# A second y tile begun by ScalarE at state 8, pieces placed anew, and W1's low parts made in two spells

## The edit

A tuple `BEGIN = (0, 8)` names the states whose product ScalarE writes. `y_t` gets one tile for each of them. VectorE leaves out the addition of state 8; states 1 to 7 and 9 to 15 are all added into the first tile. `turn_back` transposes both tiles into the same PSUM sum, so it has 8 more products. Pieces of all engines move by a unit or two. GpSimd makes the low parts of W1's first block, waits for the token split, and then makes the other three blocks; VectorE's split of W2 waits for parts of them instead of for all.

```diff
+BEGIN = (0, 8)
-        y_t = sb("y_t", [P, 2, TS, HT * P])
+        y_t = sb("y_t", [P, 2, len(BEGIN), TS, HT * P])
...
                 for tile in range(2):
                     for ts in range(TS):
-                        mm = pe.matmul(dst[:, tile * T + ts * P:tile * T + ts * P + P],
-                                       y_t[:, half, ts, (2 * pair + tile) * P:(2 * pair + tile + 1) * P], ident[:, :],
-                                       start=False, stop=tile == 1 and ts == TS - 1)
+                        for i in range(len(BEGIN)):
+                            mm = pe.matmul(dst[:, tile * T + ts * P:tile * T + ts * P + P],
+                                           y_t[:, half, i, ts, (2 * pair + tile) * P:(2 * pair + tile + 1) * P],
+                                           ident[:, :], start=False,
+                                           stop=tile == 1 and ts == TS - 1 and i == len(BEGIN) - 1)
...
+                n = BEGIN[i]
+                g = k * UNITS + STATES * half + n
                 for ts in range(TS):
                     act.wait_ge(h_turned, g * TS + ts + 1)
-                    act.activation(y_t[:, half, ts, :], h_tok[:, ts, :], ACT.Copy,
-                                   scale=c_tok[:, k % 2, ts, 0:1]).then_inc(y_begun, 1)
+                    act.activation(y_t[:, half, i, ts, :], h_tok[:, ts, :], ACT.Copy,
+                                   scale=c_tok[:, k % 2, ts, n:n + 1]).then_inc(y_begun, 1)
...
-                        if unit >= LAG and (unit - LAG) % STATES:
+                        if unit >= LAG and (unit - LAG) % STATES not in BEGIN:
                             add_y(k, unit - LAG)
...
+                    elif unit == 10:
+                        if scans:
+                            first_y(k, 0, 1)
...
+                    elif unit == 26:
+                        if scans:
+                            first_y(k, 1, 1)
...
+            for kt in range(KT):
+                low_w1(0, kt)
+            pool.wait_ge(tok_split, KT)
+            for kt in range(KT):
+                for block_ in range(1, KT):
+                    low_w1(block_, kt)
...
-                    pe.wait_ge(w1_split, f + KT)
+                    pe.wait_ge(w1_split, KT if f == 0 else KT * (KT - 1) + 1 + f // KT)
...
+                dve.wait_ge(w1_split, KT + (KT - 1) * (f // KT + 1))
                 dve.tensor_copy(w2_hi[:, f, :], slot).then_inc(split_hi, 1)
...
-            dve.wait_ge(w1_split, FT)
             split_w2(0)
```

More of the change, by code:

```diff
@@ L188, in carries, with begun @@
             return c - c // CPB
+        def begun(g):
+            return g // STATES * len(BEGIN) + sum(n <= g % STATES for n in BEGIN)
         def added(g):
-            return g - g // STATES
+            return g + 1 - begun(g)
         def wait_y(eng, g, ts):
@@ L197, in wait_y @@
                 return
-            if g % STATES == 0:
-                eng.wait_ge(y_begun, g // STATES * TS + ts + 1)
+            if g % STATES in BEGIN:
+                eng.wait_ge(y_begun, (begun(g) - 1) * TS + ts + 1)
             else:
@@ L379, in _ @@
                 inject(0, unit)
-                if unit == 6:
+                if unit == 4:
+                    keep_tail(1)
                     make_du(0, 1)
-                elif unit == 8:
+                elif unit == 9:
                     add_tap(1, 0, 0)
+                elif unit == 10:
+                    add_tap(1, 0, 1)
                 elif unit == 11:
-                    add_tap(1, 0, 1)
-                elif unit == 12:
                     add_tap(1, 0, 2)
-                elif unit == 13:
                     add_tap(1, 1, 0)
@@ L416, in _ @@
                         inject(k, unit)
-                    if unit == 1:
+                    if unit == 3:
                         if scans and not first_of_image(k):
                             first_decay(k, 1)
-                    elif unit == 6:
+                    elif unit == 4:
+                        if prepare:
+                            keep_tail(k + 1)
                         if scans:
                             make_du(k, 1)
-                    elif unit == 8:
+                    elif unit == 9:
                         if prepare:
                             add_tap(k + 1, 0, 0)
+                    elif unit == 10:
+                        if late:
+                            sum_tokens(k - 2)
+                        if prepare:
+                            add_tap(k + 1, 0, 1)
                     elif unit == 11:
                         if prepare:
-                            add_tap(k + 1, 0, 1)
-                    elif unit == 12:
-                        if prepare:
                             add_tap(k + 1, 0, 2)
-                    elif unit == 13:
-                        if prepare:
                             add_tap(k + 1, 1, 0)
@@ L440, in _ @@
                             make_carry(k, 1)
+                    elif unit == 16:
                         if prepare:
                             add_tap(k + 1, 1, 2)
-                    elif unit == 18:
-                        if prepare:
                             add_tap(k + 1, 2, 0)
-                        if late:
-                            sum_tokens(k - 2)
                     elif unit == 19:
@@ L456, in _ @@
                             add_tap(k + 1, 3, 2)
-                        if normalize:
-                            keep_tail(k + 2)
                     elif unit == 26:
+                        if prepare and not first_of_image(k + 1):
+                            first_decay(k + 1, 0)
+                    elif unit == 27:
                         if prepare:
                             make_du(k + 1, 0)
-                    elif unit == 27:
-                        if prepare and not first_of_image(k + 1):
-                            first_decay(k + 1, 0)
                     elif unit == 30:
@@ L548, in turn_back @@
                 pe.wait_ge(y_added, added(c * UNITS + STATES * (half + 1) - 1) * TS)
+                pe.wait_ge(y_begun, (2 * c + half + 1) * len(BEGIN) * TS)
                 for tile in range(2):
                     for ts in range(TS):
-                        mm = pe.matmul(dst[:, tile * T + ts * P:tile * T + ts * P + P],
-                                       y_t[:, half, ts, (2 * pair + tile) * P:(2 * pair + tile + 1) * P], ident[:, :],
-                                       start=False, stop=tile == 1 and ts == TS - 1)
+                        for i in range(len(BEGIN)):
[3 more added lines that the diff above has]
+                                           stop=tile == 1 and ts == TS - 1 and i == len(BEGIN) - 1)
                 mm.then_inc(ring_mm, 1)
@@ L658, in _ @@
                     x_proj(1, 0)
+                elif unit == 21:
                     x_proj(1, 1)
@@ L666, in _ @@
                     turn_c(1)
+                    in_tile(1, 12, 0)
                 elif unit == 25:
-                    in_tile(1, 12, 0)
+                    in_tile(1, 12, 1)
                 elif unit == 26:
-                    in_tile(1, 12, 1)
                     in_tile(1, 13, 0)
+                    in_tile(1, 13, 1)
                 elif unit == 27:
-                    in_tile(1, 13, 1)
                     token_mean(2, VAR1, sq)
@@ L743, in _ @@
                             out_tile(k - 1, 2, 0)
+                    elif unit == 12:
+                        if finish:
                             out_tile(k - 1, 2, 1)
-                    elif unit == 12:
+                            out_tile(k - 1, 2, 2)
+                    elif unit == 13:
                         if prepare:
@@ L748, in _ @@
                             in_tile(k + 1, 7, 1)
-                    elif unit == 13:
                         if finish:
-                            out_tile(k - 1, 2, 2)
                             out_tile(k - 1, 2, 3)
+                    elif unit == 14:
+                        if finish:
                             out_tile(k - 1, 3, 0)
-                    elif unit == 14:
+                    elif unit == 15:
                         if finish:
@@ L956, in decay, with first_y @@
                 last.then_inc(da_ready, 1)
-            def first_y(k, half):
-                if half == 0:
+            def first_y(k, half, i):
+                if half == 0 and i == 0:
                     act.wait_ge(*was_read(k, TURN_C))
-                if k:
+                if k and i == 0:
                     act.wait_ge(ring_mm, made(k - 1, TB3 if half else TB1))
-                g = k * UNITS + STATES * half
+                n = BEGIN[i]
+                g = k * UNITS + STATES * half + n
                 for ts in range(TS):
                     act.wait_ge(h_turned, g * TS + ts + 1)
-                    act.activation(y_t[:, half, ts, :], h_tok[:, ts, :], ACT.Copy,
-                                   scale=c_tok[:, k % 2, ts, 0:1]).then_inc(y_begun, 1)
```

(119 more changed lines are left out.)

71 lines of the change are left out of this document (28 added, 43 removed).

## What the kernel has to compute

```
h = exp(delta * A) * h + (delta * u) * B_t      # for each of 1024 channels and 16 states
y = sum over the 16 states of h * C_t           # then y + u * D, times silu(z), times out_proj
...
h = gelu(x @ W1[e] + b1[e]);  out = sum over e of w[e] * (h @ W2[e] + b2[e])
```

## Baseline

| | |
|---|---|
| median of three runs | 5303.12 us (5300.42 to 5303.28) |
| profiled execution, its span | 5301.86 us, 5300.1 us |
| granted TensorE clock, mean | 0.965 |
| busy TensorE, VectorE, ScalarE, GpSimd | 4696.6, 4105.3, 3424.4, 3392.9 us |
| scans on VectorE | 1024 of 2272 ns |
| y additions on VectorE | 1920 of 727 ns |

### Its profile

How to read it: one execution, slowest core, us unless ns; L and a number is a source line. 1 busy time by engine, 2 the same in 40 slices (tenths; PEclk the granted TensorE clock), 3 DMA queues, 4 the chain that set the end, 5 groups by cost and what they waited for, 6 DMA issues and landing times. The chain is left out here.

```text
span 5300.1 us, 72259 instructions
## 1 busy us (share of the span) xinstructions
PE 4696.6 (89%) x24243; PEld 3862.7 (73%) x24243; DVE 4105.3 (77%) x4002; ACT 3424.4 (65%) x6963; POOL 3392.9 (64%) x3845
## 2 busy tenths in 40 slices
PE   7888888888888888888888888888689999999999
PEld 5777767676777777676767776767568888888887
DVE  5999999999999999999999999999942221212121
ACT  7887888888878888888788888887522222222222
POOL 6988998999889888998899899988610000000000
PEclk8999999999999999999999999999789999999999
DMA  2111111111111111111111111111221010101010
GB/s 94 49 53 51 62 57 53 53 56 53 53 51 60 59 53 52 56 52 53 52 57 61 54 51 54 55 53 49 74 76 48 24 48 24 48 25 48 24 48 16
DMA packets 139305, 272.40 MB, mean 51 GB/s; under 512 B 12561, under 2 KB 46225, under 8 KB 138546
## 3 DMA queue, kind: packets, MB, share of 16 engines
q1 hardware_dynamic: 138936, 267.77, 15.7%
HBM read 216.86 MB, written 50.86 MB: 51 GB/s over the span
## 5 line engine op out<-in xcount | busy, mean ns | idle before, releaser
L355 POOL TENSOR_TENSOR dbh<-du,b_rep 128x1020 f32<-128x1020 f32 x1024 | 2411.7, 2355 | 121.2 <-PE h_tok L537 111.9
L1192 DVE TENSOR_TENSOR_SCAN dbh<-da,dbh 128x1024 f32<-128x1024 f32 x1024 | 2324.2, 2272 | 6.2 <-ACT da L954 6.2
L954 ACT ACTIVATE da<-delta,neg_a 128x255 f32<-128x255 f32 x4096 | 1700.4, 463 | 580.2 <-DVE dbh L1192 579.0
L537 PE MATMUL h_tok<-ident,dbh 128*128 128x128 f32 x8192 | 1201.1, 286 | 475.1 <-DVE y_t L1203 404.4
L537 PEld LDWEIGHTS h_tok<-ident,dbh 128*128 128x128 f32 x8192 | 939.1, 145 | 784.3 <-DVE dbh L1192 608.0
L1203 DVE SCALAR_TENSOR_TENSOR y_t<-h_tok,c_tok,y_t 128x512 f32<-128x512 f32 x1920 | 1323.2, 727 | 10.3 <-PE h_tok L537 8.8
L500 PE MATMUL ring<-xn,w_big 128*128 128x256 f32 x4096 | 1051.0, 397 | 31.4 <-ACT zs L902 26.8
L1556 DVE SCALAR_TENSOR_TENSOR g_lo<-g,wf,g_hi 128x512 fp32r<-128x512 f32 x256 | 192.3, 751 | 1070.2 <-ACT g_hi L1518 1070.2
L500 PEld LDWEIGHTS ring<-xn,w_big 128*128 128x128 f32 x4096 | 770.6, 199 | 152.2 <-ACT zs L902 34.3
L1514 ACT ACTIVATE g<-h_ps,early 128x512 f32<-128x512 f32 x256 | 176.1, 688 | 1014.9 <-PE h_ps L1462 1014.9
L319 POOL TENSOR_TENSOR cv<-cv,taps 128x512 f32<-128x512 f32 x384 | 489.1, 1274 | 41.5 <-ACT taps L884 26.5
(11 more groups left out here) (119 smaller groups left out, 4696.3 us busy)
## 6 DMA issues: line engine op xcount, KB each, us to landing
b_rep<-b_scr SPq DMA_DIRECT2D x512, 256.0 KB, 3.2
x_t<-in_x SPq DMA_DIRECT2D x32, 512.0 KB, 4.6
x<-in_x SPq DMA_DIRECT2D x32, 512.0 KB, 4.6
x_scr<-x SPq DMA_DIRECT2D x32, 512.0 KB, 4.3
tn_scr<-d SPq DMA_DIRECT2D x32, 512.0 KB, 3.7
tn<-tn_scr SPq DMA_DIRECT2D x32, 512.0 KB, 6.4
x2t<-x_scr SPq DMA_DIRECT2D x32, 512.0 KB, 5.4
out<-x2t SPq DMA_DIRECT2D x16, 1024.0 KB, 5.1
```

What stands on the lines that cost most here:

```text
L355: pool.tensor_tensor(slot[:, :, 1:T], du[:, half, :, 1:T], rep, ALU.mult)
L537: mm = pe.transpose(h_tok[:, ts, d * P:d * P + P], dbh[:, unit % HS, d, ts * P:ts * P + P], ident[:, :])
L954: last = act.activation(da[:, unit % DS, d, 1:T], delta[:, k % 2, HT * half + d, 1:T], ACT.Exp, scale=neg_a[:, HT * half + d, n:n + 1])
L1192: dve.tensor_tensor_scan(h, da[:, unit % DS].rearrange("p a t -> p (a t)"), h, 0.0, ALU.mult, ALU.add).then_inc(h_ready, 1)
```

## Forecast, written ahead of the run

The prediction took VectorE to bound the mixer stage: 5303 - 83 (additions) - 5 (handover) + 2 (tail) = 5217, with about 5 us allowed for late turns giving 5222 us, range 5207 to 5250.

## Measured

The edit saved 1.3% of the run time.

The changed kernel takes 5232.27 us (median, 5230.91 to 5233.98) beside 5303.20 us before (here the median of four runs, above of three): 70.9 us less, ratio 0.9868 (95% interval 0.9852 to 0.9883).

What follows compares the result with a forecast made beforehand.

Steps and rivals of the forecast that it cites:

- 64 pairs of additions at 1.30 us: Mixer, VectorE: one pair of state 8 additions leaves each half chunk, 64 in 32 chunks, saving about 83 us.
- An instruction taken off VectorE counts in full as long as the other engines keep feeding it.: Mixer stage: VectorE, busy 499.47 of 500 us, is the path, so its removed instruction time is saved in full.
- About 5 us in all for turns that come late.: Mixer: allowance of about 5 us for late turns of the states, TensorE and GpSimd both standing near nine tenths.
- The 134 us of new products: Mixer: copies on ScalarE and eight more products in each of 128 turn-backs on TensorE, some 134 us, hidden behind VectorE.
- The way to a slower kernel that the prediction named: Mixer: TensorE's turns fall behind and VectorE waits for most of 134 us of products, about 5349 us; chance of slower 0.04.
- The handover, 4 to 5 us: Handover to the experts: with only four low parts of W1 ahead of the token split, about 4 to 5 us back.
- The last chunk's tail, 2 us more: Last chunk's tail, where TensorE is alone: the further products cost some 2 us.

## Looking back

### Why the prediction was right, and what it missed

In the words used here, a unit is one scan with its decays, its turn (TensorE's transposes of the states) and its addition to y; a chunk has 32 units. The turn-back transposes y back into a PSUM bank, and the gate, VectorE's product with silu(z), reads it there.

The main cause of the 70.9 us is the one that was forecast. VectorE was busy 499.5 of 500 us in the mixer, and 64 pairs of additions at 1.30 us were taken off it: its busy time between the first and the last scan fell by 82.1 us (83 forecast). The median fell from 5303.2 to 5232.3 us (5222 forecast, within 5207 to 5250). With the terms as measured the forecast's sum closes: 5303.2 - 82.1 + 15.8 (VectorE's idle time) - 0.7 (the last chunk's tail) - 4.0 (the handover) = 5232.2.

- **"An instruction taken off VectorE counts in full as long as the other engines keep feeding it."** Right, but the condition carried more than the prediction gave it. It treated the pieces placed anew as a correction of some 5 us; that the placing was good enough was taken for granted, not worked out from rows, and to that extent the hit was luck. With the second y tile alone, and all pieces in their old places, the kernel took 5311.0 us, slower than before: VectorE's work fell by 76 us and its idle time rose from 12 to 98. With the new places alone it took 5340.1 us. Neither half is a gain; together they are.
- **What the placing does.** ScalarE's new copy waits for the turn of unit 8. In the old places it stood ahead of a read that frees a PSUM bank, TensorE stood 1.46 us for that bank with the turn of unit 9 behind it, and VectorE waited 1.95 us in each chunk. With the read put ahead of the copy, and TensorE's piece one unit later, the second y tile took 5241.3 us: two moves give 70 us. The order of the pieces in the kernel before already held this chain; no engine's busy share shows it.
- **"About 5 us in all for turns that come late."** This term was mis-sized: VectorE's idle time grew by 15.8 us. Not the turns but one gate in each chunk came late (20.8 us, 28 times). In the kernel before this gate started 2.96 us after the turn-back's end where the granted clock stayed at 1.00; the addition taken away (1.30 us) and the longer turn-back (0.90) left 0.75. What made it wait is a dip of the clock at the turn-back, to 0.56 to 0.59 in one chunk that was read closely: in the changed kernel all 27 chunks with a dip waited and none of the 4 without, and in the kernel before 19 chunks had the dip and no gate waited. Putting the gate behind one more scan gave 5219.8 us. Moving one pair of products, so that TensorE did not stand 1.18 us ahead of this stretch, gave 5208.2 us: the clock was 1.00 there in 30 of 31 chunks, and VectorE was idle for 14.0 us.
- **The 134 us of new products.** Eight more products lengthen a turn-back by 0.90 us at full clock (1.05 to 1.95), so 128 of them come to 115 us; 134 added whole lengths that overlap. They were hidden on balance, as forecast: the kernel without them took 5234.4 us, no less than with them, though TensorE had 67 us less to do. That run does not show that they cost nothing: without them the gate's wait fell from 20.8 to 4.4 us, and waits for turns grew from 1.5 to 23.9 us, with the clock at half for about 6 us at such a place. The way to a slower kernel that the prediction named, VectorE waiting for these products, did not come about; the real one was a wait for a bank behind a copy.
- **The handover, 4 to 5 us.** 4.0 us by the trace (36.6 to 32.6), and 32.6 us in every kernel that makes the low parts in two spells, 36.5 to 36.6 in every one that does not. VectorE's casts take 0.42 us where they took 1.50 beside GpSimd's subtractions. The Trainium skill says in SBUF — State Buffer, under "Who interferes with whom", that a cast can take the pair of ports that VectorE shares with GpSimd, and that the engine which issues first has the pair for its whole instruction while the other one blocks. The trace agrees: the casts stand 1.08 us longer beside subtractions of 1.27 us (their median).
- **The last chunk's tail, 2 us more.** The size was about right: the tail's two turn-backs take 1.95 us each instead of 1.05, and the changed kernel's tail takes 40.7 us, and 39.1 without the further products. It still became 0.7 us shorter than before, because in the kernel before the last products for the mean took 3.24 us, at a granted clock of 0.53 for most of that time, and 1.97 us at 1.00 in the changed one. The prediction had no term for that.

### What to carry to other kernels

Work taken off a saturated engine also takes away the time in which the others caught up: the wait of the next instruction on that engine gets as much closer as the removed one was long. So follow what stands in order ahead of it on each engine, banks that must be read first above all, and move those pieces with the change; here two moves decided between 7 us lost (5311.0) and 63 us won (5241.3). Judge such a placing only together with the change it was made for: alone it cost 36 us here. And measure how long ahead of its reader each piece is done, in many places and not in one: 2.96 us covered a dip of the clock that 0.75 us did not.

### What was not expected of the hardware

TensorE's granted clock dipped in the changed kernel to between 0.56 and 0.59 for some 4 us of a chunk (1542 to 1546 us), behind a wait of 1.18 us, with waits of 0.55, 0.55 and 1.31 us in the 13 us ahead of it, though the engine was nine tenths busy over the mixer. The change did not bring this: in the kernel before, the clock dipped at the same place in 19 of 31 chunks (0.50 in one slice of 2 us), and in 27 of 31 in the changed one. With the further products left out, 67 us of TensorE's work, the clock still dipped there in 21 chunks, and in a chunk that was read closely at a later place besides. Slices at 1.00 and at 0.50 are full and half clock, 2.4 and 1.2 GHz; slices between them hold both. The Trainium skill says in TensorE: Matmul & The Clock Gate, under "What's actually happening", that the throttled state is the default and that activity lifts it; a dip behind idle time agrees with that. It does not say why, in the chunks behind the first, the same wait of 1.18 us was followed by a dip in 26 chunks of the changed kernel and not in 4, and in none of 30 in the kernel with the second y tile and two moved pieces (5241.3 us); this stays open.
